# Computing Q for two batches at a time in a fused attention and mixture-of-experts kernel

## What was changed

Q is projected only in steps whose batch a is even, for a and a + 1 together: the moving operand is `xn_t` of both, 224 columns per weight block. `xn_t` and `q_raw` hold two batches. The first norm, its transposes and the copy to `xn_t` work on batch i + 4 instead of i + 3, and in the first step on batches 0 and 1. The statistics of the first norm and their inverse root come one step earlier. GpSimd still masks and splits Q one batch at a time.

```diff
--- before.py
+++ after.py
@@ -67,8 +67,8 @@
         half2, lnv2, lnr2, lnt2 = (sb(n, [SQ, 1]) for n in ("half2", "lnv2", "lnr2", "lnt2"))
 
         ctx_t = sb("ctx_t", [P, NSLOT, DC, SK])
-        xn, xn_t = sb("xn", [SQ, EMB]), sb("xn_t", [P, DC, SQ])
-        q_raw, q_msk = sb("q_raw", [P, DC, SQ]), sb("q_msk", [P, DC, 2, SQ])
+        xn, xn_t = sb("xn", [SQ, EMB]), sb("xn_t", [P, DC, 2, SQ])
+        q_raw, q_msk = sb("q_raw", [P, DC, 2, SQ]), sb("q_msk", [P, DC, 2, SQ])
         KLO, QHI, KHI, QLO = 0, SKP, KQ, KQ + SKP
         v_sb = sb("v_sb", [KW, NSLOT, KC, HEADS, 32])
         negmax = sb("negmax", [SQ, 2, 2, 4])
@@ -171,6 +171,9 @@
 
         def live(n):
             return n if 0 <= n < B else None
+
+        def normed(i):
+            return [0, 1] if i == FIRST else [i + 4] if i + 4 < B else []
 
         def xrow(n):
             return xa[:, n % NX, :]
@@ -346,15 +349,15 @@
                 if c is not None:
                     nm_rows(c, 0)
                 if a is not None:
-                    gp.wait_ge(s_q_raw, a + 1)
+                    gp.wait_ge(s_q_raw, a // 2 + 1)
                     wait(gp, s_qlo, a)
                     if a >= 2:
                         gp.sem_inc(s_met_gp, 1)
                         gp.wait_ge(s_stack[(a - 2) % NSLOT], 256 * ((a - 2) // NSLOT + 1))
                     for h in range(2):
                         mask = q_mask[:, h:h + 1].broadcast_to([P, DC * SQ]).rearrange("p (k q) -> p k q", k=DC)
-                        gp.tensor_tensor(q_msk[:, :, h, :], q_raw[:, :, :], mask, ALU.mult)
-                        last = gp.tensor_tensor(split[:, a % 2, :, QHI + SQ * h:QHI + SQ * h + SQ], q_raw[:, :, :], mask, ALU.mult)
+                        gp.tensor_tensor(q_msk[:, :, h, :], q_raw[:, :, a % 2, :], mask, ALU.mult)
+                        last = gp.tensor_tensor(split[:, a % 2, :, QHI + SQ * h:QHI + SQ * h + SQ], q_raw[:, :, a % 2, :], mask, ALU.mult)
                     last.then_inc(s_qhi, 1)
                     gp.wait_ge(s_qhi, a + 1)
                     gp.tensor_tensor(split[:, a % 2, :, QLO:QLO + QW], q_msk[:, :, :, :].rearrange("p k h q -> p k (h q)"),
@@ -472,22 +475,23 @@
                         value_out(c, 2, BC)
                     if k == 0 and r is not None:
                         root2(r)
-                    if k == 0 and i % GB == 0 and 1 <= i // GB + 1 < NG:
-                        root1(i // GB + 1)
+                    if k == 0 and i % GB == 3 and 1 <= (i + 5) // GB < NG:
+                        root1((i + 5) // GB)
                     if k == 1 and s is not None:
                         value_out(s, 0, BA)
                     if k == 2 and b is not None:
-                        if a is not None:
-                            act.wait_ge(s_xn_ps, a + 1)
+                        for z in normed(i):
+                            act.wait_ge(s_xn_ps, z + 1)
                         negmax_out(b, 1, BB_)
                     if k == 2 and e is not None:
                         act.wait_ge(s_pv, 4 * e + 4)
                         wait(act, s_ot_ps, e)
                         act.activation(pv_t[:, :, :], ps[:, PVB, 0:4 * SQ], ACT.Copy).then_inc(s_pv_t, 1)
-                    if k == 3 and a is not None:
-                        act.wait_ge(s_xn_ps, a + 1)
-                        wait(act, s_q_ps, a)
-                        act.activation(xn_t[:, :, :], ps[:, BB_, P:P + DC * SQ], ACT.Copy).then_inc(s_xn_t, 1)
+                    if k in (3, 4) and k - 3 < len(normed(i)):
+                        z = normed(i)[k - 3]
+                        act.wait_ge(s_xn_ps, z + 1)
+                        wait(act, s_q_ps, z // 2)
+                        act.activation(xn_t[:, :, z % 2, :], ps[:, BB_, P:P + DC * SQ].rearrange("p (m q) -> p m q", m=DC), ACT.Copy).then_inc(s_xn_t, 1)
                     if k in ((7, 9) if i == FIRST else (4, 9)) and a is not None:
                         m = k // 9
                         act.wait_ge(s_k_ps, DC * a + m + 1)
@@ -496,11 +500,11 @@
                         act.activation(split[:, a % 2, m, KHI:KHI + SK], ps[:, BB_ if m else BC, 0:SK], ACT.Identity, bias=bk_sb[:, m:m + 1]).then_inc(s_khi, 1)
                     if k == 6 and c is not None:
                         negmax_out(c, 0, BA)
-                    if k == 6 and a is not None:
-                        act.wait_ge(s_q_ps, a + 1)
+                    if k == 6 and a is not None and a % 2 == 0:
+                        act.wait_ge(s_q_ps, a // 2 + 1)
                         wait(act, s_qhi, a)
                         for m in range(DC):
-                            last = act.activation(q_raw[:, m, :], ps[:, BB_, SQ * m:SQ * m + SQ], ACT.Identity, bias=bq_sb[:, m:m + 1])
+                            last = act.activation(q_raw[:, m, :, :].rearrange("p b q -> p (b q)"), ps[:, BB_, QW * m:QW * m + QW], ACT.Identity, bias=bq_sb[:, m:m + 1])
                         last.then_inc(s_q_raw, 1)
                         if i == FIRST:
                             load_out_weights(1)
@@ -676,9 +680,10 @@
                 routed = (i - 6) // GB if i >= 6 and (i - 6) % GB == 0 and (i - 6) // GB < NU - 2 else None
                 settled = (i - 7) // GB if i >= 7 and (i - 7) % GB == 0 and (i - 7) // GB < NU - 2 else None
                 for k in range(12):
-                    if k == 0 and a is not None:
-                        wait(dve, s_xn_ps, a)
-                        dve.tensor_scalar(xn[:, :], xrow(a), mv1[:, a // GB % 2, a % GB, 0:1], rstd1[:, a // GB % 2, a % GB:a % GB + 1],
+                    if k in (0, 1) and k < len(normed(i)):
+                        z = normed(i)[k]
+                        wait(dve, s_xn_ps, z)
+                        dve.tensor_scalar(xn[:, :], xrow(z), mv1[:, z // GB % 2, z % GB, 0:1], rstd1[:, z // GB % 2, z % GB:z % GB + 1],
                                           ALU.subtract, ALU.mult).then_inc(s_xn, 1)
                     if k == 4 and e is not None:
                         dve.wait_ge(s_ot_ps, e + 1)
@@ -711,12 +716,12 @@
                         dve.bn_stats(st2[:, :], xrow(e)).then_inc(s_st2, 1)
                     if k == 1 and r is not None:
                         polish2(r)
-                    if k == 1 and i % GB == 0 and 1 <= i // GB + 1 < NG:
-                        polish1(i // GB + 1)
-                    if k == 8 and i % GB in (2, 3):
-                        g = (i + 6) // GB if i % GB == 2 else (i + 5) // GB
+                    if k == 1 and i % GB == 3 and 1 <= (i + 5) // GB < NG:
+                        polish1((i + 5) // GB)
+                    if k == 8 and i % GB in (1, 2):
+                        g = (i + 7) // GB if i % GB == 1 else (i + 6) // GB
                         if 1 <= g < NG:
-                            first = 0 if i % GB == 2 else 2
+                            first = 0 if i % GB == 1 else 2
                             dve.wait_ge(s_x[g % 4], 16 * (g // 4 + 1))
                             for n in (first, first + 1):
                                 last = dve.bn_stats(st1[:, n, :], xrow(GB * g + n))
@@ -930,7 +935,7 @@
                         else:
                             pe.wait_ge(s_x2, i - 1)
                         value_proj(s, 0, BA)
-                    if k == 1 and (a is not None or b is not None):
+                    if k == 1 and (normed(i) or b is not None):
                         if i >= 3:
                             pe.wait_ge(s_lg, i - 2)
                             if i >= 7 and (i - 7) % GB == 0 and (i - 7) // GB < NU - 2:
@@ -939,11 +944,18 @@
                             pe.wait_ge(s_klo, 2 * (i + 3))
                         if b is not None:
                             negmax_turn(b, 1, BB_)
-                        if a is not None:
-                            pe.wait_ge(s_xn, a + 1)
+                        if normed(i):
+                            z = normed(i)[0]
+                            pe.wait_ge(s_xn, z + 1)
                             for m in range(DC):
                                 last = pe.transpose(ps[:, BB_, P + SQ * m:P + SQ * m + SQ], xn[:, P * m:P * m + P], ident[0:SQ, 0:SQ])
                             last.then_inc(s_xn_ps, 1)
+                    if k == 3 and i == FIRST:
+                        pe.wait_ge(s_xn, 2)
+                        pe.wait_ge(s_xn_t, 1)
+                        for m in range(DC):
+                            last = pe.transpose(ps[:, BB_, P + SQ * m:P + SQ * m + SQ], xn[:, P * m:P * m + P], ident[0:SQ, 0:SQ])
+                        last.then_inc(s_xn_ps, 1)
                     if k == (6 if i == FIRST else 2) and a is not None:
                         if c is not None:
                             pe.wait_ge(s_v, KC * c + 3)
@@ -962,13 +974,13 @@
                         for g in range(4):
                             last = pe.transpose(ps[0:SQ, BA, P * g:P * g + P], pv_t[:, g, :], ident[:, :])
                         last.then_inc(s_ot_ps, 1)
```

(8 more changed lines are left out.)

## What the kernel has to compute

```python
def reference(x, ctx_1024, g_xattn, g_ffn, Wq, bq, Wk, bk, Wv, bv, Wo, bo, w_router, w1, w2, w3):
    # attention: heads of 16, scores / sqrt(16), softmax, then @ Wo + bo
    x = x + tanh(g_xattn[0]) * xattn(layernorm(x), ctx_1024, ctx_1024, Wq, bq, Wk, bk, Wv, bv, Wo, bo)
    # experts: softmax(x @ w_router.T), top 2, sum of weight * (silu(x @ w1) * (x @ w3)) @ w2
    x = x + tanh(g_ffn[0]) * ffn(layernorm(x), w_router, w1, w2, w3)
    return x
# x (32, 112, 256), ctx_1024 (32, 375, 256), Wq..Wo (256, 256), w1, w3 (8, 256, 352), w2 (8, 352, 256)
```

## Baseline

| | |
|---|---|
| median of 3 runs | 935.21 us (933.36 to 938.0) |
| the profiled execution's own time | 940.27 us |
| its span in the profile | 938.4 us |
| mean granted clock of TensorE | 0.959 |
| busy, share of the span: PE / PEld / DVE / ACT / POOL | 93% / 74% / 52% / 45% / 51% |
| chain that ended last: PE / DMA / issue / DVE | 84% / 7% / 3% / 3% |
| PE MATMUL L971 (Q projection) | x256, 35.5 us busy |
| PE MATMUL L870 (V projection) | x384, 100.5 us busy |
| DVE TENSOR_REDUCE L708 (row maxima) | x256, 240.8 us busy |

### One profiled run, no edit

The page is one execution under the profiler, slowest core; times in us unless marked ns, Lnnn a source line. Parts: engine busy times, 40 slices in busy tenths (PEclk is TensorE's granted clock), DMA queues, the critical chain, the costliest instruction groups (busy, mean ns, idle before and its releaser), DMA issues.

```text
span 938.4 us, 21082 instructions
## 1 busy us (share of the span) xinstructions
PE 870.3 (93%) x7208; PEld 691.4 (74%) x7208; DVE 492.4 (52%) x1155; ACT 417.8 (45%) x1083; POOL 474.8 (51%) x565
## 2 busy tenths in 40 slices
PE   7799999999999999999999998850999999999995
PEld 5578888888888888888878886740677777777773
DVE  4466666766766766866876765644122222222221
ACT  2256555656566555565555654430222222222221
POOL 6244434445544554554555453354456566665653
PEclk8899999999999999999999999775899999999998
DMA  5666666777776766665655664026243444434342
GB/s 147 154 154 164 170 148 153 185 155 166 152 184 158 160 152 141 143 147 141 152 122 136 149 139 100 22 50 163 56 68 58 62 64 68 63 63 68 58 63 29
DMA packets 99247, 110.89 MB, mean 118 GB/s; under 512 B 28668, under 2 KB 80628, under 8 KB 99144
## 3 DMA queue, kind: packets, MB, share of 16 engines
q1 hardware_dynamic: 78760, 90.95, 41.7%
q0 software_dynamic: 18240, 16.83, 11.4%
q10 hardware_dynamic: 2144, 1.77, 0.9%
HBM read 34.11 MB, written 16.15 MB: 54 GB/s over the span
## 4 chain that ended last, share of the span: by engine, by line
PE 84%; DMA 7%; issue 3%; DVE 3%; POOL 1%; ACT 1%; ACTq 1%; POOLq 0%; SPq 0%; DVEq 0%
PE ps L1064 16%; PE ps L864 11%; PE ps L841 9%; PE ps L855 9%; PE ps L870 9%; PE ps L1099 8%; PE ps L875 8%; DMA stack<-negmax_t 4%; PE ps L1010 3%; PE ps L971 3%; PE ps L1081 2%; PE ps L1087 2%; DMA out_dram<-y,idx 1%; DVE negmax L708 1%; PE ps L963 1%
## 5 line engine op out<-in xcount | busy, mean ns | idle before, releaser
L708 DVE TENSOR_REDUCE negmax<-ps 112x2 f32<-112x750 f32 x256 | 240.8, 940 | 162.4 <-PE ps L864 156.9
L470 ACT ACTIVATE probs<-ps 125x448 f32<-125x448 f32 x384 | 208.6, 543 | 231.0 <-PE ps L841 216.0
L841 PE MATMUL ps<-stack 97*125 97x224 f32 x768 | 192.9, 334 | 3.4 <-DMA stack<-negmax_t 3.1
L315 POOL DMA_DIRECT2D stack<-negmax_t x128 | 69.4, 544 | 235.5 <-ACT negmax_t L526 225.8
L841 PEld LDWEIGHTS ps<-stack 97*125 97x125 f32 x768 | 130.9, 189 | 28.3 <-DMA stack<-negmax_t 4.8
L406 POOL DMA_INDIRECT out_dram<-y,idx x63 | 100.1, 1590 | 98.3 <-issue 56.5
L864 PE MATMUL ps<-stack 96*112 96x376 f32 x512 | 143.9, 362 | 6.1 <-DVE negmax L708 5.8
L818 DVE TENSOR_TENSOR h<-silu,ps 128x352 f32<-128x352 f32 x63 | 32.8, 521 | 173.0 <-PE ps L1064 170.5
L559 ACT ACTIVATE silu<-ps 128x352 f32<-128x352 f32 x63 | 29.2, 464 | 193.1 <-PE ps L1064 191.5
L855 PE MATMUL ps<-probs,v_sb 125*32 125x112 f32 x3072 | 101.8, 266 | 0.3 <-ACT probs L470 0.3
L321 POOL DMA_INDIRECT slot_table<-pay,slots_i x64 | 64.6, 1009 | 72.1 <-PE ps L855 59.6
(11 more groups left out here) (165 smaller groups left out, 1209.4 us busy)
## 6 DMA issues: line engine op xcount, KB each, us to landing
stack<-split SPq DMA_DIRECT2D x252, 150.0 KB
ctx_t<-in_ctx_dram SPq DMA_DIRECT2D x32, 375.0 KB, 4.6
stack<-split SPq DMA_DIRECT2D x126, 94.0 KB
stack<-split SPq DMA_DIRECT2D x126, 56.0 KB
out_dram<-xa SPq DMA_DIRECT2D x32, 112.0 KB, 4.3
xn_scratch<-xn SPq DMA_DIRECT2D x32, 112.0 KB, 4.1
xa<-in_x_dram SPq DMA_DIRECT2D x7, 448.0 KB, 6.3
w_sb<-in_L_ffn_w_dram SPq DMA_DIRECT2D x8, 352.0 KB
```

The costliest lines, as they stand in the source:

```text
L315: gp.dma_start(dst[:, :, SKP + SQ * h:SKP + SQ * h + SQ], negmax_t[4 * h:4 * h + 4, half, :].bitcast(f32)).then_inc(s_nmrow[half][c % NSLO ...
L470: act.activation(probs[:, g % 2, ch, :], ps[0:KW, EXPB + k % 2, 0:4 * SQ], ACT.Exp).then_inc(s_exp, 1)
L708: dve.tensor_reduce(negmax[:, half, :, p4], ps[0:SQ, MAXB:MAXB + 2, 0:SK], axis=AX.X, op=ALU.max, negate=True).then_inc(s_max, 1)
L841: last = pe.matmul(ps[0:KW, EXPB + k % 2, QW * m:QW * m + QW], stack[:, b % NSLOT, p, KW * ch:KW * ch + KW], stack[:, b % NSLOT, p, SKP:KQ ...
```

## Timing with the edit

Slower: a run takes 0.79% more time than it did.

The changed kernel took 943.93 us (median of 6 runs, 940.89 to 944.98), the kernel before 934.92 us (median of 6). The medians are 9.0 us apart, a quotient of 1.0096. The ratio on record is 1.0079, with a 95% interval of 1.0054 to 1.0104, which is 5 to 10 us.

The account below looks back on a forecast made before the run. The prediction took TensorE to bound the attention steps; 8.5 (long steps) - 1.5 (short steps) - 0.7 (absorbed waits) + 1.5 (start) made 7.8 us slower, 942.5 us, between 936 and 947; faster 0.08, same 0.20, slower 0.72.

Parts of the forecast that it names:

- TensorE bounds the kernel: busy 447 of 450 us.: Attention steps: TensorE is busy 447.01 of 450 us at full granted clock, so its time per step is what counts.
- The forecast's second argument: Even steps: the Q projection fills the wait for the 0.94 us DVE reduction, so about 0.8 us turns into idle time.
- The pair takes 1.50 us.: Q projection for two batches: eight matmuls of 224 columns take about 1.50 us, against two projections of 0.89 us each.
- A long step grows by 0.61 us, 8.5 us in all.: Steps with the doubled Q projection: each grows by 0.61 us, in about 14 of them 8.5 us.
- A short step still wins 0.1 us, 1.5 us in all.: Steps without a Q projection: each wins some 0.1 us; fifteen give back about 1.5 us.
- The row transfer forbids more as well.: Exponent matmul in short steps: the 3.25 us transfer of the second half's rows into the stack also forbids more gain.
- Longer steps absorb 0.7 us of old waits.: Steps with the doubled projection: they absorb existing waits for the row transfer, about 0.7 us.
- The start costs 1.5 us.: Before the first Q: second norm, transpose and copy, and a longer first Q, partly regained one step later; about 1.5 us net.
- The moved norm and statistics stay off the path.: First norm and its statistics, taken earlier: they stay off the path, with no term in the sum.

## Afterwards

### Why the forecast of a slower kernel was right, and which of its steps were not

**The main cause.** A projection of Q costs TensorE 0.89 us, and it stood exactly in the time that TensorE would otherwise have waited for VectorE's reduction of the row maxima (0.94 us). Taking it out of the even steps won 0.00 us in each of them, and 11.8 us of waits for that reduction appeared where there had been 0.2; doing it for two batches in the odd steps cost 0.45 us in each of 14, 6.3 us. The moved norm statistics made VectorE late and cost another 3.9 us, of which 3.0 went away when the statistics alone were put back, and the longer start cost 2.4 us. Part of that came back where the longer steps cover old waits. Measured in all: 943.93 against 934.92 us, 9.0 us by the medians; the ratio on record is 1.0079 (1.0054 to 1.0104).

**What shows it.** With the eight matmuls computed again in every even step for nothing, about 14 us of work, the kernel stayed at 1.0072 of the kernel before. In the kernel before, half of every Q projection was left out, again about 14 us of work, and it stayed at 1.0003. With the reduction in front of the transpose shortened to one head, the even steps became 0.39 us shorter each. The kernel as a whole (939.81 against 933.87 us, ratio 1.0061) gained less, as it lost time in three places behind a wait for the transfer and at a lower clock. So VectorE, not TensorE, sets the pace in that part of the step.

**Step by step.**

- *"TensorE bounds the kernel: busy 447 of 450 us."* The reading was true and the conclusion too wide. An engine that is busy for 99% of the time can still be paced by another one, if its work just fills the wait. The forecast's second argument, that the Q projection fills the wait for the reduction (which ends at 306.35 us, and the transpose starts at 306.49), was the correct one and carried it.
- *The pair takes 1.50 us.* It took 1.52. As sixteen matmuls of 112 columns instead of eight of 224, the odd steps took 0.26 us more each: there TensorE's time counts in full, and the width does save some.
- *A long step grows by 0.61 us, 8.5 us in all.* It grew by 0.45, 6.3 us in all. The term left out the slack that TensorE already had behind the short projection: in the old kernel the weight load of the transpose stood idle for 0.17 us, and in the long steps of the changed kernel it does not. The two widths agree on it: 1.52 - 0.89 is 0.63 and the step grew by 0.45; with sixteen narrow matmuls, 1.78 - 0.89 is 0.89 and it grew by 0.71.
- *A short step still wins 0.1 us, 1.5 us in all.* It won nothing. The 0.14 us between the end of the reduction (306.35) and the transpose (306.49) looked like time that the projection cost, but in the changed kernel, with no projection there, the transpose still starts 0.15 us after the reduction (312.17 and 312.32). From the matmul before it to the transpose are 1.28 us in the old kernel (305.21 to 306.49) and 1.29 in the new one.
- *The row transfer forbids more as well.* Mostly wrong as a limit. In the changed kernel TensorE waited for it three times up to 560 us, 1.1 us in all, against six times and 1.8 us before; the longest wait, 0.53 us, lies in step 16, whose following stretch took 0.68 us more. With the reduction shortened, the 0.39 us stayed won in most even steps, and there were five waits for the transfer, 3.3 us in all.
- *Longer steps absorb 0.7 us of old waits.* Too small: 3.1 us came back in many places, and 1.7 us more in one step where a VectorE operation of the statistics had been held up for 2.42 us and is now done elsewhere.
- *The start costs 1.5 us.* It cost 2.36. The first projection started 0.9 us later and took 3.34 us instead of 2.02, both mostly at a granted clock of 0.50.
- *The moved norm and statistics stay off the path.* This step failed. With them alone moved and Q still projected per batch, the kernel took 936.6 us against 932.24, ratio 1.0040. In every fourth step the inverse root of the next group now stands in front of the settling of the routing, and the reduction of the maxima behind both: 0.45 us in five steps. In the steps before those about 0.33 us more is lost: there an operation of the statistics stands ahead of the routing's, which then falls beside a GpSimd operation of 1.15 us and takes 1.13 us instead of 0.16. With the statistics put back into their old steps most of this was gone from the trace (0.45 instead of 0.90 us in four of five steps), but the time, 1.0066 of the kernel before, can't be told from 1.0079.

The total was partly luck, as the errors of size happen to cancel: 7.8 us were forecast, and 9.0 measured by the medians. The terms as measured, 2.4 + 6.3 + 3.9 - 4.8 with 0.9 of smaller delays and -0.3 in steps 0 and 28, make 8.4 us at step 28, without a stretch of low clock that this one execution met (1.7 us, estimated from step 14's 2.00 less the 0.3 of its like). Why one stretch, behind step 12, took 0.24 us longer stays open.

### What to carry to other kernels

Before taking work off the busiest engine, look at what the instruction right behind that work waits for, and when that ends: if the work ends no later than the moment at which that instruction could have started anyway, the work is free, and making it cheaper wins nothing. The gap between the end of what is waited for and the start of the instruction is no slack by itself: it was 0.14 us with the work in front and 0.15 us without. Doing it for two steps in one turns it from work that is hidden twice into work that is hidden once and paid for, in part or in full, once. Small operations moved to another step are to be checked against what that step already has on the same engine; three operations of 0.16 us cost 0.45 us a time here, and one of 0.17 us cost another 0.3 by moving the next one beside a GpSimd operation.

### What the runs showed of the hardware

- Two short waits close together can be followed by a lower clock. In the kernel with the shortened reduction, TensorE waited 0.52 and 0.72 us within 2 us (busy 0.76 of 2.00) and the granted clock went from 1.00 to 0.66 and then 0.50, 1.2 GHz, for some 3 us; three such places lengthened their stretches by 2.46, 2.61 and 2.73 us, of which 0.72, 0.92 and 1.01 are the waits themselves. In the changed kernel the same happened once, in step 14 (0.50 from 314 to 316 us), behind waits of 0.91 and 0.26 us; the kernel with the matmuls computed again for nothing, without the longer gap, has no such place from 60 to 620 us. But it does not always happen: in step 16 of the changed kernel the waits were 0.91 and 0.53 us (busy 0.56 of 2.00 from 350 us), and the granted clock stayed at 1.00; so it did in the kernel with half of the projection left out, behind waits of 0.47 and 0.94 us. What decides between the two is open. The times of the shortened kernel spread from 934.1 to 943.5 us. That the number of such drops makes this spread is likely, but unprofiled runs don't show it. The Trainium skill, "TensorE: Matmul & The Clock Gate", section "What's actually happening", says that the array's clock is set by how busy it has recently been; the trace agrees in the four places where the clock fell, and the two where it did not leave open how.
- VectorE operations were stretched beside GpSimd operations. One of 0.17 us took 2.42 us (474.06 to 476.48) in step 23 of the kernel before, where four GpSimd operations ran from 474.34 to 476.45; it took 2.43 us in the same step with the statistics put back and with half of the projection left out. The stall of GpSimd of 2.45 us, which ended at 473.82, does not stretch it by itself: all eight kernels have that stall in step 23, and only these three, which have the operation right behind it, have the stretch. In the changed kernel an operation of 0.16 us took 1.13 us beside a GpSimd operation of 1.15 us. The Trainium skill, "SBUF — State Buffer", section "SBUF: two separate sides", says that VectorE and GpSimd share a pair of ports as an exclusive lock, for VectorE operations in a 2-port mode or with two inputs in SBUF, and that the one that comes second fully blocks. The times agree with that; no run here moved the GpSimd operations alone, so the cause is argued and not shown. Why GpSimd stood still for 2.45 us is open.
